# Attention stage of a macaron kernel: feed-forward return, layer norm, projections and attention in one written-out block

## The edit

The three blocks become one, written out without hardware loops. The return of y_rows, the layer norm, the transposes and the projections of two groups (one sequence) come first; those of the next sequence are put between the attention blocks of the current one. The layer norm's last step moves from VectorE to ScalarE, as x times the inverse deviation plus a shift that GpSimd works out in two more steps. One matmul with 64 columns of weights makes queries and keys together; the queries are read in place, so that GpSimd's copy of them is gone. The blocks of a sequence run in the order 7, 0, 6, 1, 5, 2, 4, 3. The transposes run two blocks and the mix three blocks behind the scores; four buffers hold probabilities and eight the row sums, while the mix has one PSUM buffer in place of two. The weights of the attention are loaded before y_rows comes back.

```diff
@@ -136,24 +136,6 @@
...
-def weave(eng, groups, units, ahead, behind, step):
...
@@ -1002,183 +984,297 @@
 def attend(k, w):
...
+    ORDER = (7, 0, 6, 1, 5, 2, 4, 3)
+    N = BATCH * QB
+    TURN, MIX, KEPT = 2, 3, 4
...
+    scored, summed, maxed, expd, turned, pt_ready, mixed, added = (
...
+    returned = back_counters(k)
...
+        back = S("back", [P, NG, 2, GRP, D])
+        wqk, wT, bqk = S("wqk", [QK, 2, D]), S("wT", [P, 2, 32]), S("bqk", [QK, 2])
...
+        probs, pT = S("probs", [P, KEPT, SEQ]), S("pT", [P, 2, SEQ])
...
+        top, nmax, total, inv = S("top", [P, 2]), S("nmax", [P, 2]), S("total", [P, 8]), S("inv", [P, 2])
+        shift = S("shift", [P, 2, GRP])
+        x, xn, xnT, stat, mv, rstd = k.x, k.xn, k.xnT, k.stat, k.mv, k.rstd
...
-        prepare(k, None, 0, loads, False)
...
+        ps_o, ps_p = k.ps[:, 6, 0:D], k.ps[:, 7, :]
+        def block_of(n):
+            b, i = divmod(n, QB)
+            return b, ORDER[i], b * QB + ORDER[i]
+        FIRST, SECOND = {0: 0, 3: 1}, {1: 0, 4: 1}
+        STATISTICS, NORM = {2: 0, 5: 1}, {3: 0, 6: 1}
+        ROWS, PROJECT, PUT = {3: 0, 6: 1}, {4: 0, 7: 1}, {4: 0, 7: 1}
+        def group_behind(when, n):
+            b, i = divmod(n, QB)
+            return 2 * (b + 1) + when[i] if i in when and b + 1 < BATCH else None
+        def wait(eng, signal, n):
+            if n > 0:
+                eng.wait_ge(signal.sem, signal.at(n))
...
         with nc.Block() as block:
+            @block.sync
+            def _(sp):
+                for dst, src in loads:
+                    sp.dma_start(dst, src, allow_slow_non_contiguous=True).then_inc(weights_in.sem, 16)
+                bring_back(k, sp, 2, back, returned)
+                wait(sp, weights_in, len(loads))
             @block.gpsimd
...
-                with pe.Fori(0, NG) as g:
...
-                with act.Fori(0, NG) as g:
...
-                def queries(b, q):
...
-                weave(pool, BATCH, QB, 1, 2, step)
...
-                weave(pe, BATCH, QB, 1, 2, step)
...
-                weave(act, BATCH, QB, 1, 2, step)
+                G = nc.gpsimd
+                def deviations(g):
+                    r = g % 2
+                    wait(pool, var_ready, g + 1)
+                    wait(pool, xn_ready, g - 1)
+                    G.tensor_tensor(rstd[:, r, :], mv[:, r, :, 1], k.eps[:, 0:GRP], ALU.add).then_inc(pool_own.sem, 1)
+                    wait(pool, pool_own, g * 3 + 1)
+                    G.tensor_tensor(rstd[:, r, :], rstd[:, r, :], k.minus_half[:, 0:GRP], ALU.pow).then_inc(pool_own.sem, 1)
+                    wait(pool, pool_own, g * 3 + 2)
+                    G.tensor_tensor(shift[:, r, :], rstd[:, r, :], mv[:, r, :, 0], ALU.mult).then_inc(pool_own.sem, 1)
+                    wait(pool, pool_own, g * 3 + 3)
+                    G.tensor_scalar(shift[:, r, :], shift[:, r, :], -1.0, None, ALU.mult).then_inc(rstd_ready.sem, 1)
+                G.affine_select(out=keep[:, :], in_=k.ones[:, :], compare_op=ALU.is_ge, fill=0.0, base=0,
+                                pattern=[[-1, P]], channel_multiplier=1).then_inc(masks.sem, 1)
+                wait(pool, masks, 1)
+                G.tensor_scalar(fill[:, :], keep[:, :], -1.0, 10000.0 / SCALE, ALU.add, ALU.mult).then_inc(masks.sem, 1)
+                for g in range(NG):
+                    deviations(g)
             @block.vector
...
+                def take(g, c):
+                    if c == 0:
+                        wait(dve, returned[g], 2)
+                    else:
+                        wait(dve, k.first_added, g + 1)
+                    for j in range(GRP):
+                        t = g * GRP + j
+                        xt = x[:, t * D:(t + 1) * D]
+                        ins = V.scalar_tensor_tensor(xt, back[:, g, c, j, :], k.gate[:, c, t:t + 1], xt, ALU.mult, ALU.add)
+                    ins.then_inc((k.added if c else k.first_added).sem, 1)
+                def statistics(g):
+                    r = g % 2
+                    wait(dve, k.added, g + 1)
+                    wait(dve, xn_ready, g - 1)
+                    for j in range(GRP):
+                        ins = V.bn_stats(stat[:, r, j, :], x[:, (g * GRP + j) * D:(g * GRP + j + 1) * D])
+                    ins.then_inc(stat_own.sem, 1)
+                    wait(dve, stat_own, g + 1)
+                    for j in range(GRP):
+                        ins = V.bn_aggr(mv[:, r, j, :], stat[:, r, j, :])
+                    ins.then_inc(var_ready.sem, 1)
+                def maximum(n):
+                    _, q, _ = block_of(n)
+                    r = n % 2
...
+                    wait(dve, scored, n + 1)
+                    if n == 0:
+                        wait(dve, masks, 2)
...
+                    wait(dve, own, n * 3 + 1)
...
+                    wait(dve, own, n * 3 + 2)
...
+                    wait(dve, own, n * 3 + 3)
+                    wait(dve, expd, n - 1)
...
-                weave(dve, BATCH, QB, 1, 2, step)
...
+                def add(n):
+                    _, _, t = block_of(n)
+                    r = n % 2
+                    wait(dve, expd, n + 1)
+                    V.reciprocal(inv[:, r:r + 1], total[:, n % 8:n % 8 + 1]).then_inc(summed.sem, 1)
+                    wait(dve, mixed, n + 1)
+                    wait(dve, summed, n + 1)
+                    xt = x[:, t * D:(t + 1) * D]
+                    V.scalar_tensor_tensor(xt, ps_o, inv[:, r:r + 1], xt, ALU.mult, ALU.add).then_inc(added.sem, 1)
+                for g in range(2):
+                    take(g, 0)
+                    take(g, 1)
+                    statistics(g)
+                for n in range(N + MIX + 1):
+                    if n > MIX:
+                        add(n - MIX - 1)
+                    if n < N:
+                        maximum(n)
+                        if group_behind(FIRST, n) is not None:
+                            take(group_behind(FIRST, n), 0)
+                        if group_behind(SECOND, n) is not None:
+                            take(group_behind(SECOND, n), 1)
+                        if group_behind(STATISTICS, n) is not None:
+                            statistics(group_behind(STATISTICS, n))
+                wait(dve, added, N)
+            @block.tensor
+            def _(pe):
+                def rows(g):
+                    wait(pe, xn_ready, g + 1)
+                    wait(pe, qk_ready, g)
+                    for j in range(GRP):
+                        ins = nc.tensor.transpose(ps_p[:, j * P:(j + 1) * P], xn[:, g * GRP + j, :], k.ident[:, :])
+                    ins.then_inc(transposed.sem, 1)
+                def project(g):
+                    wait(pe, xt_copied, g + 1)
+                    nc.tensor.matmul(ps_p[0:64, :], wT[:, :, :].rearrange("p a n -> p (a n)"),
+                                     xnT[:, g * GRP * P:(g + 1) * GRP * P], start=True, stop=True).then_inc(projected.sem, 1)
+                def score(n):
+                    b, q, t = block_of(n)
+                    if n % QB == 0:
+                        wait(pe, qk_ready, 2 * b + 2)
+                    wait(pe, expd, n - 1)
+                    for c in range(0, (q + 1) * P, 512):
+                        width = min(512, (q + 1) * P - c)
+                        ins = nc.tensor.matmul(ps_s[n % 2][:, c:c + width], qT[:, t * P:(t + 1) * P],
+                                               kT[:, b * SEQ + c:b * SEQ + c + width], start=True, stop=True)
+                    ins.then_inc(scored.sem, 1)
+                def turn(n):
+                    _, q, _ = block_of(n)
+                    wait(pe, expd, n + 1)
+                    wait(pe, pt_ready, n)
+                    for c in range(q + 1):
+                        ins = nc.tensor.transpose(ps_t[:, c * P:(c + 1) * P], probs[:, n % KEPT, c * P:(c + 1) * P],
+                                                  k.ident[:, :])
+                    ins.then_inc(turned.sem, 1)
+                def mix(n):
+                    b, q, _ = block_of(n)
+                    wait(pe, pt_ready, n + 1)
+                    wait(pe, added, n)
+                    for c in range(q + 1):
+                        ins = nc.tensor.matmul(ps_o, pT[:, n % 2, c * P:(c + 1) * P], xn[:, b * QB + c, :],
+                                               start=(c == 0), stop=(c == q))
+                    ins.then_inc(mixed.sem, 1)
+                wait(pe, weights_in, len(loads))
+                for i in range(2):
+                    ins = nc.tensor.transpose(ps_p[:, i * QK:(i + 1) * QK], wqk[:, i, :], k.ident[0:QK, 0:QK])
+                ins.then_inc(w_turned.sem, 1)
+                wait(pe, w_ready, 2)
+                for g in range(2):
+                    rows(g)
+                    project(g)
+                for n in range(N + MIX):
+                    if n < N:
+                        score(n)
+                    if 0 <= n - TURN < N:
+                        turn(n - TURN)
```

(143 more changed lines are left out.)

## What the kernel has to compute

```python
def _layernorm(x, axis=-1, eps=1e-05):
    m = jnp.mean(x, axis=axis, keepdims=True)
    v = jnp.var(x, axis=axis, keepdims=True)
    return (x - m) / jnp.sqrt(v + eps)
...
    def _L1_attn_ref(x, w_q, b_q, w_k, b_k):
        import jax, jax.numpy as jnp
        import numpy as np
        N_EMBD = 128
        QK_DIM = 16
        s = x.shape[-2]
        q = jnp.einsum('bsd,ed->bse', x, w_q) + b_q
        k = jnp.einsum('bsd,ed->bse', x, w_k) + b_k
        scale = 1.0 / jnp.sqrt(jnp.asarray(QK_DIM, dtype=x.dtype))
        mask = jnp.arange(s)[:, None] >= jnp.arange(s)[None, :]
        scores = jnp.einsum('bqe,bke->bqk', q, k) * scale
        scores = jnp.where(mask[None], scores, jnp.asarray(-10000.0, dtype=x.dtype))
        probs = jax.nn.softmax(scores, axis=-1)
        return jnp.einsum('bqk,bkv->bqv', probs, x)
...
    x = L0_attn_x
    x = x + 0.5 * _L0_ffn_ref(_layernorm(x, axis=-1), L0_ffn_w1s, L0_ffn_w2s, L0_ffn_w3s, L0_ffn_W1, L0_ffn_W2, L0_ffn_W3, L0_ffn_Wg)
    x = x + _L0_attn_ref(_layernorm(x, axis=-1), L0_attn_router_w, L0_attn_in_w, L0_attn_conv_w, L0_attn_conv_b, L0_attn_dt_bias, L0_attn_A_log, L0_attn_D_skip, L0_attn_norm_w, L0_attn_out_w)
    x = x + 0.5 * _L0_ffn_ref(_layernorm(x, axis=-1), L0_ffn_w1s, L0_ffn_w2s, L0_ffn_w3s, L0_ffn_W1, L0_ffn_W2, L0_ffn_W3, L0_ffn_Wg)
    x = x + 0.5 * _L1_ffn_ref(_layernorm(x, axis=-1), L1_ffn_W1, L1_ffn_b1, L1_ffn_W2, L1_ffn_b2, L1_ffn_Wg, L1_ffn_bg)
    x = x + _L1_attn_ref(_layernorm(x, axis=-1), L1_attn_w_q, L1_attn_b_q, L1_attn_w_k, L1_attn_b_k)
    x = x + 0.5 * _L1_ffn_ref(_layernorm(x, axis=-1), L1_ffn_W1, L1_ffn_b1, L1_ffn_W2, L1_ffn_b2, L1_ffn_Wg, L1_ffn_bg)
    return x
```

## Where the time went without the edit

| | |
|---|---|
| median of three runs | 2115.87 us (2114.55 to 2119.98) |
| the profiled execution's own time | 2111.63 us |
| span in its trace | 2109.8 us |
| mean granted clock of TensorE in it | 0.877 of full speed |
| PE busy, share of the span | 1704.4 us, 81% |
| DVE busy | 1382.3 us, 66% |
| ACT busy | 827.4 us, 39% |
| POOL busy | 1082.2 us, 51% |

### Profiler output for the unedited kernel

One profiled execution on the slowest core, in us unless ns is written; L12 is line 12 of the kernel. 1 busy time (PEld: TensorE's weight loads), 2 busy tenths in 40 slices (PEclk: granted clock), 3 DMA queues, 4 the chain that ended last, 5 costly groups with the idle time before them and its releaser, 6 DMA issues. The chain is left out here.

```text
span 2109.8 us, 37736 instructions
## 1 busy us (share of the span) xinstructions
PE 1704.4 (81%) x11054; PEld 1388.9 (66%) x11055; DVE 1382.3 (66%) x3089; ACT 827.4 (39%) x1826; POOL 1082.2 (51%) x1194
## 2 busy tenths in 40 slices
PE   6889643799999999999979899439883798739882
PEld 4579631488888888888856599428772266628772
DVE  4545474699999999999755355574546344574545
ACT  2223122355555555555522133135551323225551
POOL 2137460377777777776730356247773100147772
PEclk9999855799999999999979999559996667659997
DMA  6011220000000000000031011501113000401114
GB/s 215 1 27 43 58 53 0 0 1 1 1 1 1 1 1 1 1 1 2 2 121 54 21 32 42 175 12 50 49 50 98 1 0 0 130 10 49 50 50 140
DMA packets 60855, 81.54 MB, mean 39 GB/s; under 512 B 24720, under 2 KB 30896, under 8 KB 60720
## 3 DMA queue, kind: packets, MB, share of 16 engines
q1 hardware_dynamic: 46640, 51.01, 7.7%
q0 software_dynamic: 14080, 28.86, 4.9%
HBM read 54.93 MB, written 24.90 MB: 38 GB/s over the span
## 5 line engine op out<-in xcount | busy, mean ns | idle before, releaser
L838 POOL DMA_INDIRECT y_rows<-y,slot_row x220 | 215.8, 981 | 142.3 <-DVE y L963 89.6
L1617 DVE SCALAR_TENSOR_TENSOR cv<-ps,cw,cv 128x1021 f32<-128x1021 f32 (+2 forms) x192 | 245.0, 1276 | 17.2 <-ACT cv L1555 14.7
L866 PE MATMUL ps<-gT,w_slot 128*128 128x128 f32 x1760 | 250.1, 287 | 1.9 <-ACT gT L900 1.8
L878 PE MATMUL ps<-w,inner_slot 128*128 x1760 | 237.5, 278 | 5.3 <-DVE y L969 3.4
L832 POOL DMA_INDIRECT rows_in<-xn_rows,slot_token x188 | 200.9, 1069 | 69.4 <-issue 54.8
L866 PEld LDWEIGHTS ps<-gT,w_slot 128*128 128x128 f32 x1760 | 220.5, 197 | 18.8 <-issue 5.0
L878 PEld LDWEIGHTS ps<-w,inner_slot 128*128 128x128 f32 x1760 | 213.7, 192 | 13.0 <-issue 10.8
L946 DVE TENSOR_TENSOR hb<-ps,b 128x512 f32<-128x512 f32 x142 | 98.2, 692 | 161.6 <-PE ps L866 161.0
L1724 POOL TENSOR_TENSOR y<-t,sz 128x256 f32<-128x256 f32 x128 | 94.5, 738 | 183.8 <-DVE t L1661 183.8
L1462 PE MATMUL ps<-xnT,win 128*128 128x512 f32 x256 | 131.9, 641 | 31.0 <-DVE cv L1617 26.5
L1511 PE MATMUL ps<-XB,M 128*128 128x64 f32 x1024 | 142.5, 262 | 0.0
(11 more groups left out here) (271 smaller groups left out, 4212.9 us busy)
## 6 DMA issues: line engine op xcount, KB each, us to landing
w<-in_L_ffn_W SPq DMA_DIRECT2D x6, 2048.0 KB, 11.0
back<-y_rows SPq DMA_DIRECT2D x48, 256.0 KB, 5.7
xn_rows<-xn SPq DMA_DIRECT2D x32, 256.0 KB, 3.8
rows_in<-xn_rows,slot_token POOLq DMA_INDIRECT x220, 2.6
y_rows<-y,slot_row POOLq DMA_INDIRECT x220, 2.3
out_x<-x SPq DMA_DIRECT2D x8, 256.0 KB, 3.0
win<-in_L_attn_in_w SPq DMA_DIRECT2D x1, 1544.0 KB, 10.4
b<-in_L_ffn_b SPq DMA_DIRECT2D x2, 512.0 KB, 10.8
```

Of the source, the lines that this page charges most:

```text
L838: nc.gpsimd.indirect_dma_start(kept, bass.IndirectOffsetOnAxis(ap=k.slot_row[:, s:s + 1], axis=0), k.y[:, s % RING, :], None).then_inc(sto ...
L866: ins = nc.tensor.matmul(h1[:, u, b * P:(b + 1) * P], w[:, b * P:(b + 1) * P], k.gT[:, r, :], start=True, stop=True)
L878: ins = nc.tensor.matmul(py[:, q % 2, :], k.inner_slot[:, q % RING, b * P:(b + 1) * P], w_dn[:, ds(e * (FB * D) + b * D, D)], start=(b == ...
L1617: inc(V.scalar_tensor_tensor(out, piece[:, 0:SEQ - back], m.cw[:, c, i:i + 1], out, ALU.mult, ALU.add), tap_done if i < 2 else a["conv"])
```

## On the chip

The kernel now needs 1.6% less time.

The changed kernel takes 2081.85 us (median of four, 2075.84 to 2087.85) against 2115.21 before (2110.1 to 2119.98): a ratio of 0.9842, 95% interval 0.9819 to 0.9864, or 33 us less. The gain is clear of noise but under 2%; with 2% as the threshold for a faster kernel this is "the same", to which the forecast gave a chance of 0.02. Half of the forecast gain of 62 us came, and the time lies just above the range of 2030 to 2080.

The account below looks back on a forecast made before the run. The prediction took the first 61 us as serial and the attention as bound by TensorE at a low granted clock. 17 us ahead plus 128 of attention made 145 against 207, 62 less: 2054 us, range 2030 to 2080.

Parts of the forecast that it names:

- Serial part: Ahead of the first scores: only one sequence's share of the preparation stays serial, estimated at 17 us.
- The middle sequences: Second and third of four attention sequences, with the next one's preparation under them: 30 us each.
- TensorE's work at the quicker speed: Attention, per sequence: 36 tiles of scores, transposes and mix, 22.8 us, plus about 3 for the next sequence's rows and projections.
- a few waits of TensorE for the norm: Attention: some TensorE waits for the next sequence's layer norm were expected to remain; no size of their own given.
- the 3 us for rows and projections: Attention, per sequence: TensorE's work on the next sequence's rows and projections, about 3 us.
- the 128 that I had summed: Whole attention: 36 us for the first sequence, 30 for the next two, 27 for the last, 5 to drain.
- The first sequence: First of four attention sequences: 36 us, while the clock is still low.
- the last with its drain: Fourth attention sequence: 27 us, and 5 to drain.
- VectorE's 23 us per sequence: Attention: VectorE takes 16 us plus about 7 per sequence and stays below the sequence times.
- ScalarE's 18.4: Attention: ScalarE stays below the forecast sequence times; the prediction's text gives no figure for it.
- The strongest case for a slower kernel: Stage: clock never rises, sequences take twice 25.8 us, stage 223 us, kernel 2132; chance of slower overall 0.03.

## Afterwards

### Why the prediction was half right

**The main cause.** I had forecast 2054 us, 62 us less: 17 us from the first addition to the first scores, and 128 us of attention with the next sequence's preparation under it, 30 of them for each of the two middle ones of the four sequences. Measured were 2081.85 us, 33 us less (ratio 0.9842, 0.9819 to 0.9864). Most of the shortfall is TensorE's clock. The preparation of the next sequence stops TensorE in the middle and at the end of each sequence, for up to 3 us at a time. Behind these stops its clock is granted at about half, 0.50 to 0.55, and the middle sequences take 44.1 us each. Stops and clock were told apart from the amount of work by two runs: with the same instructions, and the preparation begun a block or two earlier so that the norm stands one block ahead of its reader, the kernel took 2058.6 us, and with useless matmuls in the stops, and every wait kept, 2068.5 us.

**Where the 33 us come from.** I had put most of the gain down to the return, layer norm and projections, which stood alone ahead of the attention and are now mostly under it. The first scores do start 24.7 us after the stage begins and not 64.2, but the attention takes 159.5 us where it took 146.1. With all preparation put ahead again and the rest of the change kept, the kernel took 2091.7 us (ratio 0.9865, 0.9811 to 0.9920), with 64 us ahead of the first scores and an attention of 125 us. So the overlap, as it was built, gave back in the attention nearly all that it saved ahead of it, and a gain from it is not shown. Some 28 of the 33 us, by the ratio, are there without it, from an attention that is quicker in itself.

**Serial part: right in kind, 4 us short.** I expected 17 us from the first addition to the first scores; it was 19.4 (1614.76 to 1634.2). The addition itself starts 5.3 us behind the start of the stage, where it was 3.4 before, because the weight loads are issued first and the return of the rows begins only 1.8 us into the stage.

**The middle sequences: the step that failed.** I gave each 30 us, from TensorE's work at the quicker speed (25.8 us) and "a few waits of TensorE for the norm". Work and waits were near enough: the waits left room for 4.2 us, and TensorE was idle for 5.9 and 6.7; the 3 us for rows and projections, which no row of the trace before shows, were 3.7 in the run with the earlier preparation. The clock was not. A stop of 3 us was counted as 3 us. Measured, the sequences take 44.1 us at a clock of 0.69; with the preparation begun earlier they take 31.5 us at 0.89 and 0.95. Of the 12.6 us, 9 to 10 are TensorE's own instructions running slower and about 3 idle time. Twice 14 us is 28 of the 31.5 us by which the attention exceeds the 128 that I had summed.

**The other terms.** The first sequence was to take 36 us and took 39.7; the last with its drain 32 and took 31.4, at a clock of 0.89, as it has nothing to prepare. VectorE's 23 us per sequence were 21.9, and ScalarE's 18.4 stayed below TensorE's. The strongest case for a slower kernel, a clock that never rises (223 us for the stage), did not come as a whole: the stage took 184, though its middle sequences ran at 0.69.

**The longer lags.** The change names them, and I took them as part of a quicker attention without pricing them. With the preparation begun earlier, lags of one and two blocks give 2052.4 us and lags of two and three 2058.6, with overlapping intervals: no gain from the lags is shown. With all four sequences prepared first, the attention took 125 us against 146.1 before, so it is quicker in itself; which of the order of the blocks, the eight buffers of row sums and the hardware loop that is gone does it was not tried. What can be seen is that ScalarE's waits for the addition two blocks back, 94.5 us in the trace before, are gone.

### What to carry to other kernels

When side work is put into the queue of the engine that bounds a stage, place each link of its chain at least one step ahead of its reader: here the same instructions, moved by a block or two, gave another 23 us by the medians and some 19 by the ratios. Price a stop of TensorE by the granted clock of the stretch behind it and not by its length: about 3 us of idle time per sequence stood beside 9 to 10 us of slower matmuls. A view of waits that shows few and short waits does not clear them; read it beside the clock by stretches.

### What the runs showed of the hardware

TensorE's clock can stay low under full load. With all preparation ahead, TensorE was busy for 51.91 of the 52 us from 1680 to 1732 at a granted 0.50, and the rise came near 1732; in the changed kernel, whose sequence began after a shorter quiet part, 0.77 was seen 15 to 20 us after the first scores. The Trainium skill, "TensorE: Matmul & The Clock Gate", section "Part 1: The HAM clock gate (the "warmup" mystery)", has the clock set by how busy TensorE has been recently. The falls behind the stops agree with that, these 52 us do not, and what held the clock down in them stays open.

Nor does every stop bring a fall. In the run with the useless matmuls a stop of 1.47 us near 1673 was followed by 0.50 from 1676 to 1684, and a stop of the same length at the same place of the next sequence by 1.00.
